# Sample positions by a repeating DMA read from DRAM instead of a TensorE product, clipped from SBUF

## The chip, the cores and the metric

The kernel runs on all eight NeuronCores of one Trainium2 chip. The batch of 64 elements is split by eight, so each core works on 8 elements of its own and no core talks to another. The metric is the device time of the slowest core in microseconds, lower is better.

## What is computed

One block of a transformer: an attention with sampled keys, then a mixture of eight experts of which two count. Cut to what matters:

```python
# x: 64 x 256 x 256, ctx: 64 x 120 x 256, H = 16 heads of HD = 16, NK = 5 samples for each query and head
xq = layernorm(x)
K, V, Qp = ctx @ Wk.T + bk, ctx @ Wv.T + bv, xq @ Wq.T + bq
off = (Qp @ Woff.T + boff)                                  # per query, head and sample
loc = mod(ref + off + query_index, length - 1)
ix = ((loc / (120 - 1) * 2 - 1 + 1) * 120 - 1) / 2          # a position among 120 keys
x0 = floor(ix); dx = ix - x0
sk = 0.5 * ((1 - dx) * K[x0] + dx * K[x0 + 1])              # outside of 0..119: zero
sv = 0.5 * ((1 - dx) * V[x0] + dx * V[x0 + 1])
attn = softmax(Qp / sqrt(HD) . sk)                          # over the 5 samples
x = x + (attn . sv) @ Wo.T + bo
h = layernorm(x)
w = softmax(h @ Wr.T + br); keep the two largest of 8, the others 0
x = x + sum_e w[e] * (h @ We[e].T + be[e])
```

## The kernel before

The interpolation is written as a product. For one sample position p and key row r the factor is clip = min(1, max(0, p - r + 1)), a ramp from 0 to 1; a matrix of these factors (128 rows of keys, one column for each query) times the *differences* of neighbouring rows of K and V gives the interpolated row. So for every position the number p has to stand in all 128 partitions.

A core goes through its 8 elements ("batches") one after another and overlaps them. The sampling of one batch is cut into 20 **units** (5 samples x 4 groups of heads). A unit has four heads of 256 queries, so its clip tile is 128x1024. Its way through the engines:

- **spread** (TensorE, L1292): four bf16 products of 128x256 with a table of zeros and ones (`spread`, a load of 1280 KB at the start). They add the three bf16 parts of the position (`ix_hi`, `ix_mid`, `ix_lo`, set by L734, L923, L739, L928 and carried to the tile `pos` by three DMAs of 40 KB, L528) and take the row number off. The result, p - r + 1, stands in `spread_ps`, one of two pairs of PSUM banks.
- **clip**: either VectorE in one step from PSUM (L856, max with 0 then min with 1), or ScalarE in two (L685 Relu(1 - v) from PSUM, L692 the same on its own result in SBUF). `direct(b)` says which: batches 0 and 1 give 10 of the 20 units to VectorE, the others 7. There are four `clip` buffers (`CB`).
- **gather** (TensorE, L1308): sixteen passes per pair of units into the one bank `gather_ps`; ScalarE copies it out (`gathered`, L699), GpSimd multiplies it by the queries (L624).

After the 20 units of a batch: scores (L1345), softmax, `weights` (L1329, which spreads the softmax over the rows, into bank `misc[0]`), the product with the values (VectorE L985), sums on GpSimd (L633), the output projection (L1359), the second layernorm, router, the choice of two experts and eight expert jobs (L1460, L1465) that VectorE (L1114, L1120) or ScalarE (L787) weigh. Batches with sampling ahead of them have one bank, `expert_ps`, for the jobs; the last three borrow three halves of `spread_ps` (`free_ps`).

The two experts are chosen on VectorE by small instructions: `max` of eight (L1078), `max_index` (L1084), a cast of the indices to f32 (L1088), four comparisons with a row of numbers (`picked`, L1094), a sum (L1102).

The order of work on each engine is a list written out by hand: `PLAN` (with changes for single batches in `DIFFER`) gives each stage its *moment*, counted in units from the start of its batch's sampling; batch b begins at moment 20 b. Every engine runs through the moments and issues what is due, in order. A wait on a semaphore therefore holds all that stands behind it on that engine. All DMAs are issued by SyncE (SP), from one queue, also in this order.

## Time and profile before

| | |
|---|---|
| time, median of 3 runs | 490.59 us (489.76 to 491.9) |
| the profiled execution's own time | 490.63 us |
| its span on the slowest core (core 6) | 488.6 us (cores: 482.7 to 488.6) |
| TensorE (PE) busy, matmuls | 408.9 us, 84% |
| VectorE (DVE) busy | 343.0 us, 70% |
| ScalarE (ACT) busy | 295.2 us, 60% |
| GpSimd (POOL) busy | 264.3 us, 54% |
| DMA: bytes moved, mean rate | 16.16 MB, 33 GB/s |
| mean granted TensorE clock, core 6 | 0.942 |

The span is the time between the first and the last instruction of that core; some 2 us lie around it. The busy time of an engine is a mean over very different parts: loads and set-up (to about 34 us), the first three batches of sampling, where no expert work exists yet (to about 148 us), four periods in which sampling, values and experts of different batches overlap (to about 372 us), and the end, in which the last sampling runs out (the last clip ends at 406 us) and the experts of the last three batches follow (to 489 us). The clip loop as a whole, from the first clip at 32 us to the last, is 374 us for 160 units, or 2.34 us for each.

### The profile page before, as it was taken

The page shows a single profiled execution, that of the slowest core. Times are in us where ns is not written, and L with a number is a line of the kernel's source. Part 1 is how long each engine was busy: PE and PEld are TensorE (multiplying, and loading weights), DVE is VectorE, ACT ScalarE, POOL GpSimd, SP SyncE. Part 2 cuts the span into 40 slices and gives each one's busy share as a digit, 9 for nine tenths or more (in the row PEclk, how much of TensorE's full clock was granted, in tenths as well). Part 3 has the DMA queues.
Part 4 walks back from the last instruction along what each step waited for, and adds up shares of the span by engine and source line. Part 5 has one row for each costly group of instructions (what it writes and reads, how often), then busy time and mean ns, then how long its engine had stood idle before and what let it go on. Part 6 is the DMA issues. An engine that isn't in the chain of part 4 may idle for free.

```text
span 488.6 us, 11072 instructions; the slowest of 8 cores (482.7 to 488.6 us)
## 1 busy us (share of the span) xinstructions
PE 408.9 (84%) x3440; PEld 256.9 (53%) x3440; DVE 343.0 (70%) x693; ACT 295.2 (60%) x427; POOL 264.3 (54%) x229
## 2 busy tenths in 40 slices
PE   1577879897989789888999799979987998978885
PEld 1343445453456446555665466535654665555663
DVE  1576857957886757788767768586577667889843
ACT  0349799996896567857865496947774673011110
POOL 2126665467646654659546736667447547427223
PEclk9989899999899889999998799989999798898979
DMA  7930010100010001000300002000200000010000
GB/s 188 343 85 1 5 40 5 50 23 1 17 61 1 2 1 53 23 2 2 97 0 3 2 5 60 3 1 1 59 8 23 7 27 1 1 54 22 2 21 21
DMA packets 16029, 16.16 MB, mean 33 GB/s; under 512 B 5230, under 2 KB 14862, under 8 KB 15718
## 3 DMA queue, kind: packets, MB, share of 16 engines
q1 hardware_dynamic: 15974, 15.47, 10.7%
q8 instruction: 29, 0.48, 0.4%
q14 instruction: 26, 0.21, 0.1%
HBM read 11.40 MB, written 2.10 MB: 28 GB/s over the span
## 4 chain that ended last, share of the span: by engine, by line
PE 51%; DVE 17%; issue 16%; ACT 9%; DMA 2%; POOL 1%; SPq 1%; DVEq 1%; ACTq 0%; POOLq 0%
PE gather_ps L1308 10%; PE expert_ps L1465 10%; PE spread_ps L1292 10%; PE spread_ps L1465 4%; DVE clip L856 3%; PE misc L1402 3%; PE misc L1359 3%; ACT clip L685 3%; DVE picked L1094 2%; ACT clip L692 2%; PE misc L1418 2%; PE expert_ps L1460 2%; PE misc L1345 2%; DVE prod_v L985 2%; PE misc L1329 2%
## 5 line engine op out<-in xcount | busy, mean ns | idle before, releaser
L624 POOL TENSOR_TENSOR prod_k<-gathered,q_il 128x512 f32<-128x512 f32 x80 | 103.9, 1303 | 86.8 <-ACT gathered L699 61.2
L685 ACT ACTIVATE clip<-spread_ps 128x1024 f32<-128x1024 f32 x98 | 100.8, 1028 | 33.7 <-PE spread_ps L1292 33.2
L1292 PE MATMUL spread_ps<-pos,spread 128*128 128x256 bf16 x640 | 97.7, 279 | 15.8 <-DVE clip L856 11.8
L692 ACT ACTIVATE clip<-clip 128x1024 f32<-128x1024 f32 x98 | 104.3, 1065 | 3.2
L633 POOL TENSOR_TENSOR sum_v<-sum_v,prod_v 128x512 f32<-128x512 f32 x56 | 73.3, 1316 | 46.6 <-DVE prod_v L985 46.4
L1308 PE MATMUL gather_ps<-clip,dkv 128*32 128x256 f32 x1280 | 90.4, 398 | 8.0 <-ACT clip L692 5.6
L856 DVE TENSOR_SCALAR clip<-spread_ps 128x1024 f32<-128x1024 f32 x62 | 75.2, 1213 | 19.8 <-PE spread_ps L1292 19.6
L1292 PEld LDWEIGHTS spread_ps<-pos,spread 128*128 128x128 bf16 x640 | 55.4, 100 | 62.3 <-issue 55.1
L699 ACT COPY gathered<-gather_ps 128x512 f32<-128x512 f32 x80 | 47.0, 587 | 28.8 <-PE gather_ps L1308 28.5
L1308 PEld LDWEIGHTS gather_ps<-clip,dkv 128*32 128x32 f32 x1280 | 34.6, 111 | 42.7 <-issue 30.8
L1465 PE MATMUL expert_ps<-we_hi,mx_lo 128*128 128x512 f32 x92 | 48.1, 523 | 0.0
L985 DVE TENSOR_TENSOR prod_v<-misc,gathered 128x512 f32<-128x512 f32 x56 | 38.3, 684 | 12.5 <-PE misc L1329 12.4
L1114 DVE SCALAR_TENSOR_TENSOR acc<-expert_ps,gate,acc 128x256 f32<-128x256 f32 x59 | 28.5, 483 | 21.3 <-PE expert_ps L1465 17.1
L1465 PE MATMUL expert_ps<-we_hi,mx_hi 128*128 128x512 f32 x92 | 38.8, 422 | 0.0
L1465 PE MATMUL expert_ps<-we_lo,mx_hi 128*128 128x512 f32 x92 | 38.8, 422 | 0.0
L1329 PE MATMUL misc<-pr_part,weigh 128*128 128x256 bf16 x140 | 28.0, 283 | 10.0 <-DVE prod_v L985 7.1
L641 POOL TENSOR_TENSOR stream<-stream,part 128x512 f32<-128x512 f32 x16 | 20.5, 1281 | 25.3 <-ACT part L787 24.9
L1460 PE MATMUL expert_ps<-be_rows,pick 96*128 96x512 bf16 x46 | 18.7, 406 | 7.2 <-DVE acc L1114 5.8
L1329 PEld LDWEIGHTS misc<-pr_part,weigh 128*128 128x128 bf16 x140 | 11.2, 99 | 23.4 <-issue 21.9
L1345 PE MATMUL misc<-prod_k,cons 128*32 128x160 f32 x512 | 23.4, 322 | 0.0
L1465 PEld LDWEIGHTS expert_ps<-we_hi,mx_hi 128*128 128x128 f32 x92 | 18.7, 204 | 4.5
L1465 PEld LDWEIGHTS expert_ps<-we_lo,mx_hi 128*128 128x128 f32 x92 | 18.9, 205 | 3.8
(140 smaller groups left out, 660.1 us busy)
## 6 DMA issues: line engine op xcount, KB each, us to landing
x_sb<-in_x SPq DMA_DIRECT2D x8, 256.0 KB, 3.1
gathered<-in_we SPq DMA_DIRECT2D x1, 2048.0 KB, 15.7
stream<-in_x SPq DMA_DIRECT2D x8, 256.0 KB, 2.9
out<-stream SPq DMA_DIRECT2D x8, 256.0 KB, 2.3
spread<-in_spread SPq DMA_DIRECT2D x1, 1280.0 KB, 8.9
ctx_sb<-in_ctx SPq DMA_DIRECT2D x8, 120.0 KB, 3.0
pr_part<-pr_parts SPq DMA_DIRECT2D x24, 40.0 KB, 1.9
wkv_sb<-in_wkv SPq DMA_DIRECT2D x1, 512.0 KB, 6.2
```

The source lines that it names most:

```text
L624: nc.gpsimd.tensor_tensor(prod_k[:, u:u + 2, :], gathered[b.par][:, u:u + 2, :], q, ALU.mult).then_inc(prod_k_done, 1)
L633: nc.gpsimd.tensor_tensor(s, s, prod_v[:, (m - HP) % VB, :], ALU.add).then_inc(sum_v_done[m % HP], 1)
L685: nc.scalar.activation(clip[:, u % CB, :], spread_ps[u % 2][:, :], ACT.Relu, bias=1.0, scale=-1.0).then_inc(relu_done, 1)
L692: nc.scalar.activation(c, c, ACT.Relu, bias=1.0, scale=-1.0).then_inc(cap_done, 1)
L699: nc.scalar.copy(flat(gathered[b.par][:, u:u + 2, :]), gather_ps[:, :]).then_inc(gathered_done, 1)
L856: nc.vector.tensor_scalar(clip[:, u % CB, :], spread_ps[u % 2][:, :], 0.0, 1.0, ALU.max, ALU.min).then_inc(direct_done, 1)
L985: nc.vector.tensor_tensor(into, weights_ps(b, m), flat(gathered[b.par][:, 2 * m:2 * m + 2, :]), ALU.mult).then_inc(prod_v_done, 1)
L1292: mm = nc.tensor.matmul(spread_ps[u % 2][:, j * Q:(j + 1) * Q], spread[:, h % HALF * NK + k, :], pos[b.par][:, h // HALF, :], start=True, ...
L1308: mm = nc.tensor.matmul(gather_ps[32 * j:32 * j + 32, u % 2 * Q:(u % 2 + 1) * Q], dkv[b.par][:, 32 * h:32 * h + 32], clip[:, u % CB, j * Q ...
L1329: mm = nc.tensor.matmul(weights_ps(b, m)[:, u % 2 * Q:(u % 2 + 1) * Q], weigh[:, u % HG, :], pr_part[:, :, u // HG, :], start=True, stop=True)
L1345: mm = nc.tensor.matmul(misc[1][32 * g:32 * g + 32, 0:NK * QR], score_w[:, g % 2, r, :], prod_k[:, :, r * QR:(r + 1) * QR].rearrange("p (k ...
L1465: mm = nc.tensor.matmul(job_ps(b, j), xs[:, d, t * P:(t + 1) * P], ws[:, d, EJ * c * OUT_D:EJ * (c + 1) * OUT_D], start=False, stop=(n == ...
```

## The change

The spread products go, with their table, the three bf16 parts and their DMAs. In their place:

- **store_ix** (SP): one DMA writes the 80x256 f32 positions of a batch to a small DRAM tensor `units_ix`. It is due at moment -6 of the batch, behind `position` (-6.25) on ScalarE.
- **fetch** (SP): for every unit, one DMA reads its 4 KB (1024 f32) from DRAM once for each of 128 partitions, into `clip`: 512 KB written, 160 such DMAs. It is due 5 moments ahead of its unit, into one of now eight `clip` buffers (`CB = 8`), and waits for the gather that read the buffer last.
- **bound** (VectorE, even units, 10 of 20 in every batch): two steps in place in SBUF, subtract a per-partition number then max with 0, then min with 1. **relu** and **cap** (ScalarE, odd units): the same two activations as before, both now from SBUF.
- The PSUM banks of `spread_ps` are shared out: two for `gather_ps`, two for `weights_ps`, two for `expert_ps`, so each of these is double; `misc` keeps its two. The last three batches' jobs use four banks.
- The choice of the two experts: `max_index`, the cast and the four comparisons go; a small copy (`chosen`) and two `match_replace` (`others`) come, and the gate is weight minus others.
- `head_weights` (three DMAs of 40 KB on SP that wait for the softmax parts) is due at 33.25 in all batches, where it was 32.5, and 21 to 22.5 in three of them. Nearly all other moments stay.

```diff
-STARTING = (0, 1)
-EARLY_DIRECT = (1, 3, 5, 7, 9, 11, 13, 15, 17, 19)
-DIRECT = (1, 4, 7, 10, 13, 16, 19)
-CB = 4
+HALVED = (1, 3, 5, 7, 9, 11, 13, 15, 17, 19)
+WHOLE = tuple(u for u in range(UNITS) if u not in HALVED)
+CB = 8
...
-    "spread": tuple(range(0, 20)), "relu": tuple(range(0, 20)), "ramp": tuple(range(0, 20)),
-    "cap": tuple(u + 0.75 for u in range(0, 20)),
+    "fetch": tuple(u - 5 for u in range(0, 20)), "bound": WHOLE, "relu": HALVED, "cap": tuple(u + 0.75 for u in HALVED),
...
-    "load": -40, "positions": -13.5, "head_weights": 32.5, "load_stream": 33, "store": 91.25,
+    "load": -40, "store_ix": -6, "head_weights": 33.25, "load_stream": 33.5, "store": 91.25,
...
+            def store_ix(b):
+
+                sp.wait_ge(ix_done, b.n + 1)
                 if b.has(2):
-                    sp.wait_ge(spread_full, UNITS * (b.n - 1))
...
+                    sp.wait_ge(gather_full, UNITS * (b.n - 1))
+                sp.dma_start(bass.AP(units_ix.tensor, b.par * UNITS * GH * Q, [[Q, HALF], [HALF * Q, UNITS // 2], [1, Q]]),
+                             ix[:, :]).then_inc(ix_stored[b.par], 16)
+
+            def fetch(b, u):
+
+                if u == 0:
+                    sp.wait_ge(ix_stored[b.par], 16 * (b.pair + 1))
+                if place(b, u) >= CB:
+                    sp.wait_ge(gather_full, place(b, u) + 1 - CB)
+                sp.dma_start(clip_of(b, u), bass.AP(units_ix.tensor, (b.par * UNITS + u) * GH * Q, [[0, P], [1, GH * Q]])
+                             ).then_inc(fetched[place(b, u) % CB], 16)
...
-            def unit(b, u):
-
-                dve.wait_ge(spread_full, UNITS * b.n + u + 1)
-                if b.has(1) or u >= CB:
-                    dve.wait_ge(gather_full, UNITS * b.n + u + 1 - CB)
-                nc.vector.tensor_scalar(clip[:, u % CB, :], spread_ps[u % 2][:, :], 0.0, 1.0, ALU.max, ALU.min
-                                        ).then_inc(direct_done, 1)
+            def bound(b, u):
+
+                unit_fetched(dve, b, u)
+                nc.vector.tensor_scalar(clip_of(b, u), clip_of(b, u), rowc(R_LOW), 0.0, ALU.subtract, ALU.max
+                                        ).then_inc(ramp_done, 1)
+                dve.wait_ge(ramp_done, whole(b, u) + 1)
+                nc.vector.tensor_scalar(clip_of(b, u), clip_of(b, u), 1.0, None, ALU.min).then_inc(bound_done, 1)
...
-            def top_index(b):
+            def choose(b):
                 dve.wait_ge(best_done, QT * (b.n + 1))
-                nc.vector.tensor_copy(seen[:, :], best[:, 0, 0:1])
+                nc.vector.tensor_copy(chosen[:, :, 0:TOP], best[:, :, 0:TOP]).then_inc(chosen_done, 1)
+
+            def leave_others(b):
+                dve.wait_ge(chosen_done, b.n + 1)
+                nc.vector.tensor_copy(seen[:, :], chosen[:, 0, 0:1])
                 for t in range(QT):
-                    nc.vector.max_index(best_i[:, t, :], best[:, t, :], weight[:, t, :]).then_inc(index_done, 1)
...
+                    nc.vector.match_replace(others[:, t, :], chosen[:, t, :], weight[:, t, :], 0.0).then_inc(others_done, 1)
...
-            def spread_out(b, u):
...
-                for j in range(GH):
-                    h = GH * g + j
-                    mm = nc.tensor.matmul(spread_ps[u % 2][:, j * Q:(j + 1) * Q], spread[:, h % HALF * NK + k, :],
-                                          pos[b.par][:, h // HALF, :], start=True, stop=True)
-                mm.then_inc(spread_full, 1)
...
-                if u % 2 == 0 and (b.has(1) or u >= 2):
-                    pe.wait_ge(gathered_done, UNITS // 2 * b.n + u // 2)
+                if u % 2 == 0 and pair >= 2:
+                    pe.wait_ge(gathered_done, pair - 1)
```

TensorE's queue in the second batch's sampling, at its positions and context products. Before:

```order
L1395 MATMUL misc<-xn_t,wpos 80x256 x2
L1292 MATMUL spread_ps<-pos,spread 128x256 x4
L1384 MATMUL misc<-cons,ctx_sb 128x128 x2
L1292 MATMUL spread_ps<-pos,spread 128x256 x4
L1308 MATMUL gather_ps<-clip,dkv 32x256 x8
L1292 MATMUL spread_ps<-pos,spread 128x256 x4
L1402 MATMUL misc<-wkv_sb,dctx_t 128x512
L1292 MATMUL spread_ps<-pos,spread 128x256 x4
L1308 MATMUL gather_ps<-clip,dkv 32x256 x8
```

And with the change, at the same place of TensorE's queue (L1322, L1311, L1329 and L1244 are the new line numbers of the positions, context, keys and gather products):

```order
L1322 MATMUL misc<-xn_t,wpos 80x256 x2
L1311 MATMUL misc<-cons,ctx_sb 128x128 x2
L1244 MATMUL gather_ps<-clip,dkv 32x256 x8
L1329 MATMUL misc<-wkv_sb,dctx_t 128x512
L1244 MATMUL gather_ps<-clip,dkv 32x256 x8
```

What moved: the rows of spread products between the others are gone, and the rest keeps its order.

VectorE's queue at the choice of experts of the first batch. Before:

```order
L1078 MAX best<-weight 128x8 x2
L1082 COPY seen<-best 128x1
L1084 MAX_INDEX best_i<-best,weight 128x8 x2
L1088 CAST best_f<-best_i 128x16
L1094 SCALAR_TENSOR_TENSOR picked<-cons,best_f,weight 128x8 x4
L985 TENSOR_TENSOR prod_v<-misc,gathered 128x512
L856 TENSOR_SCALAR clip<-spread_ps 128x1024
L1102 TENSOR_TENSOR gate<-picked 128x16
```

With the change, on VectorE from the clip ahead of that choice on (L831 and L834 are the two steps of `bound`, L951 is the product with the values):

```order
L831 TENSOR_SCALAR clip<-clip,cons 128x1024
L834 TENSOR_SCALAR clip<-clip 128x1024
L1035 TENSOR_TENSOR weight<-expd,m_inverse 128x2x8
L1042 COPY seen<-weight 128x1
L1044 MAX best<-weight 128x8 x2
L1048 COPY chosen<-best 128x2x2
L1052 COPY seen<-chosen 128x1
L1054 MATCH_REPLACE others<-chosen,weight 128x14 x2
L951 TENSOR_TENSOR prod_v<-weights_ps,gathered 128x512
L1061 TENSOR_TENSOR gate<-weight,others 128x16
```

What moved: each clip of VectorE is now a pair, there are ten pairs in a batch, and the choice is shorter.

SP's queue in the middle of the kernel, with the change (L519 is store_ix, L528 fetch, L538 head_weights, L549 and L490 loads of x, L493 of ctx, L543 the store of a result):

```order
L519 DMA units_ix<-below 8x10x256
L528 DMA clip<-units_ix 128x1024 x6
L490 DMA x_sb0<-in_x 128x2x256
L493 DMA ctx_sb0<-in_ctx 120x256
L528 DMA clip<-units_ix 128x1024 x12
L543 DMA out_0<-stream0 128x2x256
L528 DMA clip<-units_ix 128x1024 x2
L538 DMA pr_part<-pr_parts 16x8x160 x3
L549 DMA stream0<-in_x 128x2x256
```

Before, the same stretch of SP's queue held only the small DMAs:

```order
L528 DMA pos<-ix_hi 40x2x256
L528 DMA pos<-ix_mid 40x2x256
L528 DMA pos<-ix_lo 40x2x256
L543 DMA out<-stream 128x2x256
L538 DMA pr_part<-pr_parts 16x8x160 x3
L549 DMA stream<-in_x 128x2x256
```

What moved: 20 fetches of 512 KB for each batch stand between the other DMAs, one behind another, and a wait of any of those holds the fetches behind it.

## Rows read from the trace of the kernel before

**Rows 1.** Page, part 4: shares of the chain that ended last, by line.

```profile
PE gather_ps L1308 10%; PE expert_ps L1465 10%; PE spread_ps L1292 10%; PE spread_ps L1465 4%; DVE clip L856 3%; PE misc L1402 3%; PE misc L1359 3%; ACT clip L685 3%; DVE picked L1094 2%; ACT clip L692 2%; PE misc L1418 2%; PE expert_ps L1460 2%; PE misc L1345 2%; DVE prod_v L985 2%; PE misc L1329 2%
```

**Rows 2.** Windows: stretch, length, busy time by engine (instructions), granted clock, DMA share, GB/s.

```profile
34.00:148.00 114.00, 95.95 (x1004) 54.28 (x1002) 84.41 (x117) 98.95 (x137) 70.12 (x56) 0.97 0.08 22
148.00:372.00 224.00, 201.84 (x1814) 129.25 (x1813) 161.45 (x335) 155.87 (x225) 134.10 (x115) 0.95 0.06 18
204.00:262.00 58.00, 53.25 (x508) 34.59 (x509) 44.22 (x90) 44.00 (x64) 37.99 (x32) 0.97 0.07 21
372.00:489.00 117.00, 96.27 (x568) 62.94 (x566) 81.77 (x201) 32.51 (x55) 55.04 (x46) 0.89 0.06 19
```

**Rows 3.** Windows of line L1292 alone (spread, PE and its weight loads).

```profile
34.00:148.00 114.00, 36.84 (x252) 21.41 (x252) 0.97 0.08 22
148.00:372.00 224.00, 50.94 (x330) 28.34 (x328) 0.95 0.06 18
```

**Rows 4.** Windows of L856 alone: units clipped by VectorE.

```profile
34.00:148.00 114.00, 32.80 (x28) 0.97 0.08 22
148.00:372.00 224.00, 35.15 (x29) 0.95 0.06 18
```

**Rows 5.** Windows of L685 alone: units clipped by ScalarE, first step.

```profile
34.00:148.00 114.00, 36.03 (x35) 0.97 0.08 22
148.00:372.00 224.00, 55.52 (x54) 0.95 0.06 18
```

**Rows 6.** Windows of L1094 alone (VectorE, comparisons that pick the experts).

```profile
148.00:372.00 224.00, 10.82 (x16) 0.95 0.06 18
372.00:489.00 117.00, 4.61 (x16) 0.89 0.06 19
```

**Rows 7.** Groups by shape: operation, count, busy us, mean ns, idle before it.

```profile
L692 ACT ACTIVATE clip<-clip 128x1024 f32<-128x1024 f32 x98 | 104.3, 1065 | 3.2
...
L928 DVE SCALAR_TENSOR_TENSOR ix_lo<-ix_mid,cons,rest 80x256 bf16<-80x256 bf16 x8 | 6.2, 773 | 5.5 <-ACT ix_mid L739 5.5
...
L923 DVE SCALAR_TENSOR_TENSOR rest<-ix_hi,cons,below 80x256 f32<-80x256 bf16 x8 | 4.6, 570 | 5.9 <-ACT ix_hi L734 5.9
...
L1088 DVE CAST best_f<-best_i 128x16 f32<-128x16 uint32 x8 | 3.7, 458 | 0.6
```

**Rows 8.** VectorE's tensor_scalar lines from SBUF to SBUF: duration ns min/median/max.

```profile
L1177 DVE TENSOR_SCALAR prod_v<-gathered x4: 677/688/1794, 34.0 to 51.9; 128x1024 uint32<-128x1024 uint32 x4
...
L1039 DVE TENSOR_SCALAR upper<-mx_t x8: 410/746/1501, 148.8 to 466.0; 128x512 uint32<-128x512 uint32 x8
...
L875 DVE TENSOR_SCALAR xn<-x_sb,moments,rstd x16: 401/414/1359, 9.5 to 298.3; 128x256 f32<-128x256 f32 x16
```

**Rows 9.** Groups by shape of VectorE's tensor_scalar lines from SBUF to SBUF.

```profile
L875 DVE TENSOR_SCALAR xn<-x_sb,moments,rstd 128x256 f32<-128x256 f32 x16 | 9.3, 618 | 1.8 <-POOL rstd L583 1.8
L1028 DVE TENSOR_SCALAR part<-stream,m_moments,m_rstd 128x256 f32<-128x256 f32 x16 | 8.6, 582 | 1.2 <-POOL m_rstd L590 1.1
...
L1039 DVE TENSOR_SCALAR upper<-mx_t 128x512 uint32<-128x512 uint32 x8 | 6.4, 800 | 9.9 <-ACT mx_t L768 9.9
...
L887 DVE TENSOR_SCALAR upper<-xn_t 128x512 uint32<-128x512 uint32 x8 | 4.6, 575 | 0.0
```

**Rows 10.** Timeline from 34 us: start, duration, engine and line.

```profile
34.89 2.37 POOL L652 TENSOR_TENSOR we_lo<-gathered,prod_v 128x1024 fp32r<-128x1024 f32 x1 [8.48 <-DVE prod_v L1177]
...
36.01 1.79 DVE L1177 TENSOR_SCALAR prod_v<-gathered 128x1024 uint32<-128x1024 uint32 x1
```

**Rows 11.** Group of GpSimd's commonest operation.

```profile
L624 POOL TENSOR_TENSOR prod_k<-gathered,q_il 128x512 f32<-128x512 f32 x80 | 103.9, 1303 | 86.8 <-ACT gathered L699 61.2 <-PE misc L1345 22.2 <-DVE prod_v L985 3.1
```

**Rows 12.** Window 14 to 26 us of the loads: rate, and a DMA by itself (issues).

```profile
14.00:26.00 12.00, 7.45 (x20) 4.10 (x20) 7.77 (x26) 3.50 (x8) 1.87 (x3) 1.00 1.00 334
...
x_sb<-in_x SPq DMA_DIRECT2D x8, 256.0 KB, 3.1
```

321 lines of the change are left out of this document (121 added, 200 removed).

## The prediction, made before the changed kernel was run

> **What bounds the kernel now.** I read the chain that ended last first, then the windows by stage, then the groups of the lines that the change touches. The chain lies on TensorE (PE) for most lines: gather 10%, experts 10%, spread 10% [rows 1]. The windows say where it is the limit. In the first three periods of sampling (34 to 148 us) ScalarE is the fullest engine, 98.95 of 114 us or 87%, with PE at 84% and VectorE at 74%. In the four full periods (148 to 372 us) PE is the fullest, 201.84 of 224 us or 90%, VectorE stands at 161.45 (72%), ScalarE at 155.87, GpSimd at 134.10 [rows 2]. The highest share that any engine reaches over a whole period is PE's 53.25 of 58 us, 92% [rows 2]; I take that as the share at which an engine is the bound. DMA is busy for 6 to 8% [rows 2]. So the change takes work from the bound of the middle part. The question is what it gives to VectorE and to the DMA engines.
>
> **PE.** The spread products were 36.84 us of the first stretch and 50.94 us of the second [rows 3]. PE falls to 59.1 of 114 and 150.9 of 224 us, 52% and 67%: it is no bound any more. The double banks for gather, weights and experts take waits from it too; at that share they earn nothing of their own.
>
> **ScalarE.** It clipped 35 units in the first stretch and 54 in the second, VectorE 28 and 29 [rows 4, 5]. A step from SBUF takes 1065 ns against 36.03/35 = 1029 ns from PSUM [rows 5, 7], so a unit costs 2.13 us. With every second unit it has 32 of some 64 and 42 of some 84: in the first stretch 98.95 - 36.0 - 35 x 1.065 + 32 x 2.13 = 93.8, in the second 155.9 - 55.5 - 54 x 1.065 + 42 x 2.13 = 132.4 us. Neither is a bound.
>
> **VectorE, the step that decides.** A unit cost 32.80/28 = 1.17 us or 35.15/29 = 1.21 us from PSUM [rows 4]. The new one has two steps from SBUF to SBUF. The nearest row to the second step is L1177, a tensor_scalar of the same 128x1024 f32 words: 677 ns at least [rows 8]. L1039, of 512 columns, takes 410 [rows 8], so a column costs (677 - 410)/512 = 0.52 ns and 256 columns would take 277. L875, of 256 columns with two numbers for each partition, takes 401 [rows 8], so such a number costs some 62 ns. The first step has one (R_LOW): 739 ns. A unit is 1.42 us by itself.
>
> It is not by itself. The same lines have a maximum that is about 1.1 us above their minimum [rows 8], and the timeline shows why: L1177 begins at 36.01 us while a GpSimd operation runs from 34.89 for 2.37 us, to 37.26; it ends at 37.80, 0.54 us behind that end [rows 10]. So such a VectorE operation waits for a running GpSimd operation. GpSimd is busy for 60 to 62% of both stretches [rows 2], with operations of 1.30 us [rows 11]. The mean wait, mean minus minimum, is 0.22 us for L875, 0.18 for L1028, 0.17 for L887 and 0.39 for L1039 [rows 8, 9] (L1028 has the form of L875, L887 that of L1039); over their 48 instructions 0.22 us. I take 0.22 for each step, since most instructions of that kind show about it: 1.86 us for a unit. The ends are 0 and 0.39: 1.42 to 2.20 us.
>
> That a running GpSimd operation holds VectorE is also in the Trainium skill (SBUF — State Buffer, "Who interferes with whom"): the ports are an exclusive lock, held for a whole instruction. An estimate from that rule is 0.6 x 1.30 / 2 = 0.39 us for each step. The trace's mean of 0.22 is smaller, and I go by the trace.
>
> VectorE in the first stretch: 84.4 - 32.8 + 32 x 1.86 = 111.1, less ix_rest and ix_low of three batches, 3 x (0.57 + 0.77) = 4.0 [rows 7]: 107.1 us. At 92% that is 116.4 us for what now takes 114: **+2.4 us**. In the second stretch: 161.5 - 35.2 + 42 x 1.86 = 204.4, less 4 x 1.34 = 5.4, less the comparisons, 10.8 [rows 6], less four times the cast (0.46 [rows 7], for which a small copy comes, some 0.15): 187.0 us, against 132 and 151 of the others. At 92%, 203.3 us for 224: **-20.7 us**. VectorE replaces PE as the bound. The two match_replace stand where the two max_index stood, and I give them the same price.
>
> **The end.** From 372 us on, 13 units of sampling are left; PE loses about 7 us there and VectorE gains about as much. The comparisons are 4.61 us for four batches [rows 6], 1.15 each, and the gate waits for them. With the cast, 1.4 us for a batch; for the last two I count them on the chain, and 2 us for the rest of the stretch (PE's banks): **-5 us**.
>
> **The start.** The position of the first batch now goes to DRAM and back, two DMAs in a row, where three small DMAs did. A load of 256 KB by itself lands 3.1 us after its issue [rows 12]. Against this stand two small splits and the 1280 KB table, 3.9 us at the 334 GB/s at which the loads run [rows 12]. I count **0**.
>
> **SP's queue.** Of what a fetch stands behind, store_ix waits for a position due at -6.25 while the fetches run 5 moments ahead, and head_weights and the stores wait for work of earlier moments. With eight buffers these waits are covered; if the cover were gone, a fetch that comes late costs VectorE or ScalarE the whole delay.
>
> **DMA.** A unit is 524,288 bytes. At the 334 GB/s that the 16 engines reach when they are full, with all eight cores loading [rows 12], that is 1.57 us, 251 us for 160 and 100 us for the 64 units of the first stretch, less than the 116 above: hidden. This is the upper bound of the rate; that 128 reads of the same 4 KB run at it is shown nowhere. The lower bound is one DMA at a time: 3.1 us for 256 KB and 0.78 for 256 KB more, 3.9 us for a unit. I take the upper one, since up to eight fetches are in flight, as the loads at the start are.
>
> The Trainium skill has a rule against this step: DMA: Bandwidth & Descriptors, "Latency and other measured facts", gives 103 GB/s where the rows read by the partitions lie large powers of two apart, so that all streams hit the same place in step; a repeated source would be such a case at worst. By an estimate from that figure a unit would take 5.1 us, the loop 814 us and the kernel over 900. No row here shows it.
>
> **Sum.** 490.6 + 2.4 - 20.7 - 5 = 467.3 us, made against the profiled execution's own 490.63, which is the median's 490.59 as well. With a unit at 1.42 us the VectorE terms become 93.0/0.92 = 101.1 (-12.9) and 168.5/0.92 = 183.2 (-40.8): 432 us, but the early part would then be at the DMA's 100 us and ScalarE, at 93.8/0.92 = 102, and the hand-written order was made for PE as the bound, so I put the low end at 445. The case's own range is 445 to 485.
>
> **Rivals.**
> - *The repeated read is slow.* The clip loop runs from 32 to 406 us, 374 us or 2.34 us for a unit. From 2.37 us (221 GB/s) on the kernel is slower than before. Half-way between the bounds, 2.74 us, the loop takes 438 us, and of the -5 of the end I keep -3: 490.6 + 64 - 3 = 552 us; at 3.0 us 594; at the lower bound of 3.9 us 738. For it: no such read is in the trace, and the need is high, 20 fetches in 38 us early on, 276 GB/s on each of eight cores. Against it: 334 GB/s is reached in bursts by all cores. Chance 0.31.
> - *VectorE and GpSimd block each other.* With 2.20 us for a unit (L1039's wait) VectorE has 118.0 and 201.3 us, at 92% 128.3 (+14.3) and 218.8 (-5.2): 490.6 + 14.3 - 5.2 - 5 = 495 us; with GpSimd's own delay, up to 510. It decides above some 0.37 us of wait for a step. For it: GpSimd is busy for 60%, and 160 such steps come, the second of each pair right behind the first, where a GpSimd operation that waited may go ahead. Chance 0.14.
> - *Nothing moves.* PE is relieved, but chains across engines (scores, softmax, position, DVE's order) set the period, and the time stays within 0.5%: 488 to 493. For it: ScalarE, not PE, is the fullest for the first 114 us. Chance 0.08.
> - *More is freed.* The waits for GpSimd stay rare: 435 to 445. Chance 0.05.
>
> **How the numbers follow.** The forecast has 0.42, and its time, 467, is the predicted one. The range of 445 to 590 leaves out the last case and the part of the first rival above 3.0 us a unit, some 0.15, so it holds 0.8. A measurement of this kernel tells 0.5%, 2.5 us, from no change. Faster by over that: 0.42 + 0.05 + 0.03 (a part of the second rival, which may end a little better) = 0.50; within it 0.09; slower 0.41.
>
> **What would show it.** Right: no L1292 rows; VectorE above 85% between 34 and 372 us, its new steps at 0.74 and 0.68 us at least and 0.9 to 1.0 in the mean; PE near 67%; a fetch lands some 3.5 us after its issue and nobody waits for it; the period is 51 us in place of 56. Wrong: VectorE and ScalarE wait for the DMA of clip, the DMA share is near 1 and a unit takes over 2.37 us; or the steps' mean is above 1.1 us; or the clip loop ends at 406 us as before, with all engines less busy.

## The result, and the profile after

The changed kernel takes **514.94 us** (median of 4 runs, 514.81 to 518.56) where the kernel before took 490.17 us beside it on the same chip (489.56 to 491.9): ratio 1.0517, 95% interval 1.0464 to 1.0571, so 5% slower. The prediction was 467 us, faster. The profiled execution took 514.81 us with a span of 513.2 us, 24.6 us longer than the 488.6 us of before.

The page, parts 1, 4 and 5 (shares of the span; then line, engine, operation, tiles, count, busy us, mean ns, idle before it and its releaser), answers [rows 1, 7, 11]:

```profile
PE 368.8 (72%) x2800; PEld 215.1 (42%) x2800; DVE 420.5 (82%) x741; ACT 265.9 (52%) x375; POOL 302.3 (59%) x229
...
DVE 33%; PE 23%; issue 21%; DMA 11%; ACT 4%; POOL 3%; SPq 2%; DVEq 1%; POOLq 0%; ACTq 0%
...
L1244 PE MATMUL gather_ps<-clip,dkv 128*32 128x256 f32 x1280 | 108.5, 447 | 85.7 <-DVE clip L834 53.2
L626 POOL TENSOR_TENSOR prod_k<-gathered,q_il 128x512 f32<-128x512 f32 x80 | 120.2, 1510 | 69.0 <-ACT gathered L698 48.0
...
L685 ACT ACTIVATE clip<-clip,cons 128x1024 f32<-128x1024 f32 x80 | 92.2, 1152 | 39.3 <-DMA clip<-units_ix 39.1
...
L834 DVE TENSOR_SCALAR clip<-clip 128x1024 f32<-128x1024 f32 x80 | 93.2, 1165 | 8.5
...
L831 DVE TENSOR_SCALAR clip<-clip,cons 128x1024 f32<-128x1024 f32 x80 | 77.0, 963 | 22.5 <-DMA clip<-units_ix 22.4
```

PE fell from the bound to 72% and VectorE took its place at 82%. A unit on VectorE costs 963 + 1165 = 2.13 us, not 1.86. GpSimd's query product grew from 1303 ns [rows 11] to 1510.

The windows, in the columns and stretches of [rows 2], and then the same work batch by batch (from the eviction of one batch's queries, L728, to the next):

```profile
34.00:148.00 114.00, 66.13 (x622) 28.23 (x622) 88.44 (x110) 79.65 (x101) 67.09 (x44) 0.78 0.91 271
148.00:372.00 224.00, 178.96 (x1411) 107.19 (x1412) 205.70 (x358) 135.26 (x194) 156.93 (x115) 0.85 0.67 209
...
29.00:82.00 53.00, 26.66 (x197) 9.68 (x196) 37.85 (x45) 35.49 (x42) 29.52 (x17) 0.70 0.90 266
82.00:123.00 41.00, 26.04 (x259) 12.66 (x259) 29.94 (x43) 29.60 (x40) 16.32 (x13) 0.80 0.90 253
123.00:170.00 47.00, 30.33 (x272) 13.77 (x272) 40.41 (x57) 29.01 (x40) 33.28 (x24) 0.82 0.81 242
170.00:385.00 215.00, 173.14 (x1406) 105.81 (x1408) 199.97 (x351) 129.48 (x187) 150.05 (x109) 0.88 0.69 216
```

The start of that eviction marks each batch well in every kernel. Where the time went reads off these starts in ScalarE's timelines (L745 before, L728 after; us):

```
batch                    0     1      2      3      4      5      6      7    end of span
before                 31.1  70.2  102.3  144.0  200.5  251.8  307.2  360.7  488.6
after                  29.1  82.0  123.2  170.3  223.2  279.1  331.2  384.5  513.2
```

**Up to batch 3: 26.3 us lost. From batch 3 to 7: 216.7 against 214.2 us, 2.5 us won where 20.7 were expected. The end: 127.9 against 128.7 us, nothing won.** In the middle VectorE is busy for 199.97 of 215 us, 93%. In the three early periods nothing is full: VectorE has 37.85 + 29.94 + 40.41 = 108.2 of 141 us (77%), ScalarE 94.1, PE 83.0, and the DMA engines stand at 0.81 to 0.90.

The 26.3 us come from three places: the first period takes 52.9 us for 39.1 (+13.8), the second 41.2 for 32.1 (+9.1), the third 47.1 for 41.7 (+5.4), and 2.0 us come off since the first batch starts earlier. So half of the loss lies in the first period. There PE's clock was lower too. The first period of the kernel before, then its gather products in both kernels (before, changed):

```profile
31.00:70.00 39.00, 30.60 (x290) 17.50 (x291) 28.07 (x33) 34.13 (x45) 24.86 (x17) 0.94 0.06 16
```

```profile
L1308 PE MATMUL gather_ps<-clip,dkv 128*32 128x256 f32 x166 | 11.3, 384 | 5.2 <-ACT clip L692 4.7 <-ACT gathered L699 0.3
```

```profile
L1244 PE MATMUL gather_ps<-clip,dkv 128*32 128x256 f32 x168 | 17.9, 523 | 23.3 <-DVE clip L834 12.9 <-ACT clip L691 10.4
```

A mean granted clock of 0.94 became 0.70, between its two levels of 2.4 and 1.2 GHz, and the same product takes 523 ns for 384.

Who waits for whom (releaser; us in all, times, longest), first over the whole span, then for SyncE's queue:

```profile
PE gather_ps L1244 <- DVE clip L834: 53.2, 35, 4.4
ACT gathered L698 <- PE gather_ps L1244: 50.0, 33, 5.0
...
ACT clip L685 <- DMA clip<-units_ix: 39.1, 26, 5.1
PE gather_ps L1244 <- ACT clip L691: 32.1, 25, 3.4
```

```profile
DVE clip L831 <- DMA clip<-units_ix: 22.4, 10, 4.8
```

```profile
SPq L527 <- PE gather_ps L1244: 234.6, 84, 10.6
...
SPq L536 <- DVE pr_parts L939: 27.4, 7, 6.6
```

ScalarE and VectorE wait 39.1 and 22.4 us for fetched units, of which 22.6 and 22.4 us lie before 170 us. The issues of the two stretches 34 to 148 and 148 to 372 us (count, KB each, median us from issue to landing) show why:

```profile
clip<-units_ix SPq DMA_DIRECT2D x51, 512.0 KB, 10.8
...
clip<-units_ix SPq DMA_DIRECT2D x80, 512.0 KB, 6.3
```

The prediction had 3.5 us for such a landing. With eight buffers and 10.8 us a fetch, a buffer that PE frees is of use again only after the landing and two clipping steps.

One place shows SyncE's queue at work, by its timeline and ScalarE's:

```profile
101.98 6.21 SPq L538 DMA_DIRECT2D pr_part<-pr_parts  x3
108.24 0.57 SPq L549 DMA_DIRECT2D stream<-in_x  x1
108.97 0.70 SPq L519 DMA_DIRECT2D units_ix<-below  x1
109.77 4.80 SPq L528 DMA_DIRECT2D clip<-units_ix  x6
```

```profile
116.04 1.15 ACT L685 ACTIVATE clip<-clip,cons 128x1024 f32<-128x1024 f32 x1 [5.08 <-DMA clip<-units_ix]
```

SyncE stands at the head weights for 6.2 us; the fetch behind them is issued at 109.77 us, and ScalarE, which needs it, stands for 5.08 us.

### The profile page after: what moved, and what is told of

It is laid out like the page before. It is cut to its first block, busy times and chain, and to the rows that moved or that the text cites. A ratio compares the mean times of both kernels' runs of the same rounds, so it can differ in the third digit from the quotient of the medians.

```text
span 513.2 us, 9747 instructions; the slowest of 8 cores (502.7 to 513.2 us)
## 1 busy us (share of the span) xinstructions
PE 368.8 (72%) x2800; PEld 215.1 (42%) x2800; DVE 420.5 (82%) x741; ACT 265.9 (52%) x375; POOL 302.3 (59%) x229
## 4 chain that ended last, share of the span: by engine, by line
DVE 33%; PE 23%; issue 21%; DMA 11%; ACT 4%; POOL 3%; SPq 2%; DVEq 1%; POOLq 0%; ACTq 0%
DMA clip<-units_ix 9%; DVE clip L831 8%; PE gather_ps L1244 6%; PE expert_ps L1391 4%; DVE prod_v L951 3%; DVE clip L834 2%; PE gather_ps L1391 2%; DVE acc L1073 2%; PE weights_ps L1256 2%; ACT clip L691 2%; PE misc L1272 2%; PE misc L1286 2%; DMA bq_il_sb<-in_bq_il 1%; POOL sum_v L635 1%; DVE sum_v L966 1%
## 5 line engine op out<-in xcount | busy, mean ns | idle before, releaser
L1244 PE MATMUL gather_ps<-clip,dkv 128*32 128x256 f32 x1280 | 108.5, 447 | 85.7 <-DVE clip L834 53.2
L685 ACT ACTIVATE clip<-clip,cons 128x1024 f32<-128x1024 f32 x80 | 92.2, 1152 | 39.3 <-DMA clip<-units_ix 39.1
L834 DVE TENSOR_SCALAR clip<-clip 128x1024 f32<-128x1024 f32 x80 | 93.2, 1165 | 8.5
L1244 PEld LDWEIGHTS gather_ps<-clip,dkv 128*32 128x32 f32 x1280 | 37.0, 119 | 141.2 <-issue 133.9
L831 DVE TENSOR_SCALAR clip<-clip,cons 128x1024 f32<-128x1024 f32 x80 | 77.0, 963 | 22.5 <-DMA clip<-units_ix 22.4
L691 ACT ACTIVATE clip<-clip 128x1024 f32<-128x1024 f32 x80 | 84.9, 1061 | 3.3 <-ACT clip L685 0.4
L951 DVE TENSOR_TENSOR prod_v<-weights_ps,gathered 128x512 f32<-128x512 f32 x64 | 43.1, 679 | 1.5 <-PE weights_ps L1256 1.4
L1256 PE MATMUL weights_ps<-pr_part,weigh 128*128 128x256 bf16 x160 | 35.2, 309 | 7.5 <-DVE prod_v L951 4.6
L1286 PE MATMUL misc<-wo_sb,sum_v 128*128 128x256 f32 x64 | 20.6, 458 | 10.6 <-DVE sum_v L966 10.6
L1256 PEld LDWEIGHTS weights_ps<-pr_part,weigh 128*128 128x128 bf16 x160 | 11.5, 106 | 32.9 <-issue 31.8
L1329 PE MATMUL misc<-wkv_sb,dctx_t 128*128 128x512 f32 x32 | 22.2, 795 | 3.4 <-ACT dctx_t L717 3.4
L1391 PEld LDWEIGHTS expert_ps<-we_hi,mx_lo 128*128 128x128 f32 x104 | 22.2, 213 | 5.4 <-issue 2.1
```

The costliest lines, as they stand in the source:

```text
L685: nc.scalar.activation(clip_of(b, u), clip_of(b, u), ACT.Relu, bias=rowc(R_RAMP), scale=-1.0).then_inc(relu_done, 1)
L691: nc.scalar.activation(clip_of(b, u), clip_of(b, u), ACT.Relu, bias=1.0, scale=-1.0).then_inc(cap_done, 1)
L831: nc.vector.tensor_scalar(clip_of(b, u), clip_of(b, u), rowc(R_LOW), 0.0, ALU.subtract, ALU.max).then_inc(ramp_done, 1)
L834: nc.vector.tensor_scalar(clip_of(b, u), clip_of(b, u), 1.0, None, ALU.min).then_inc(bound_done, 1)
L951: nc.vector.tensor_tensor(into, weights_ps[m % 2][:, :], flat(gathered[b.par][:, 2 * m:2 * m + 2, :]), ALU.mult).then_inc(prod_v_done, 1)
L1244: mm = nc.tensor.matmul(gather_ps[u // 2 % 2][32 * j:32 * j + 32, u % 2 * Q:(u % 2 + 1) * Q], dkv[b.par][:, 32 * h:32 * h + 32], clip_of(b ...
```

## The experiments

The kernels of a group ran on one chip beside the kernel before (e1 to e4, two runs each and six of e4; e5 to e8, e9 to e11, e12 with e13, e14 with e15, e16 with e17, four or five each), whose own median was 490.3 to 492.8 us there. The starts are those of one profiled core, so 1 to 2 us of them say nothing. All results first, with the starts of batches 1, 3 and 7 (us) and the middle's mean period, (batch 7 - batch 3)/4:

```
kernel                     us     ratio to before [95%]        b1      b3      b7    period
before                   490.2                                70.2   144.0   360.7   54.2
after                    514.9   1.0517 [1.0464, 1.0571]      82.0   170.3   384.5   53.6
e1_small_fetch           513.7   1.0455 [1.0399, 1.051]       82.6   168.6   381.8   53.3
e2_distinct_rows         510.5   1.0391 [1.0335, 1.0446]      82.0   165.9   382.0   54.0
e3_pool_small            467.2   0.9509 [0.9447, 0.9571]      83.7   166.2   346.1   45.0
e4_choice_only           477.9   0.9731 [0.9697, 0.9766]      70.2   144.2   349.7   51.4
e5_no_fetch              508.9   1.0344 [1.0291, 1.0397]      84.0   164.8   378.0   53.3
e6_no_fetch_pool         440.2   0.8952 [0.8912, 0.8993]      83.0   147.1   322.0   43.7
e7_act_more              508.5   1.0355 [1.0306, 1.0404]      82.9   171.6   379.0   51.9
e8_late_heads            514.0   1.0440 [1.0385, 1.0496]      84.9   170.4   384.3   53.5
e9_before_pool_small     462.5   0.9418 [0.937, 0.9466]       71.8   142.5   342.6   50.0
e10_strided              518.5   1.0555 [1.0511, 1.0599]      83.9   176.0   389.5   53.4
e11_late_experts         537.9   1.0977 [1.0919, 1.1035]     104.0   193.3   407.8   53.6
e12_one_step             475.5   0.9680 [0.9622, 0.9737]      82.7   164.6   355.3   47.7
e13_old_choice           519.6   1.0584 [1.0528, 1.0639]      83.0   169.8   387.7   54.5
e14_late_copies          514.7   1.0495 [1.0439, 1.0551]      83.3   171.8   383.7   53.0
e15_first_small          516.0   1.0508 [1.0457, 1.056]       82.2   171.8   384.8   53.3
e16_small_one_copies     452.4   0.9196 [0.9156, 0.9236]      75.9   144.5   327.0   45.6
e17_one_and_copies       480.0   0.9740 [0.9693, 0.9787]      78.4   167.7   358.7   47.8
```

**Are the fetches the bound? e1, e2, e5.** My theory after the first reading was that the transfers set the early part.

e1:
```diff
+                cols = GH * Q if place(b, u) < CB else GH * Q // 4
-                sp.dma_start(clip_of(b, u), bass.AP(units_ix.tensor, ..., [[0, P], [1, GH * Q]])
+                sp.dma_start(clip_of(b, u)[:, 0:cols], bass.AP(units_ix.tensor, ..., [[0, P], [1, cols]])
```


> The changed kernel (514.9 us), but from the ninth unit on each fetch moves only the first quarter of its columns (128 KB in place of 512 KB); the clip steps still work on all 1024 columns, so three quarters of them hold old numbers. Theory A (the DMA engines are the bound of the first 120 us, 2.0 us for a unit at 264 GB/s, and VectorE of the rest): the part from 34 to 154 us shortens by 10 to 20 us, the middle stays at some 60 us for a period, total 495 to 505 us, and nobody waits for the DMA of clip. Rival B (VectorE with GpSimd is the bound from the start, and the DMA is late only because nobody asks earlier): 511 us or more.

e2:
```diff
-                sp.dma_start(clip_of(b, u), bass.AP(units_ix.tensor, (b.par * UNITS + u) * GH * Q, [[0, P], [1, GH * Q]])
+                sp.dma_start(clip_of(b, u), bass.AP(x.tensor, u % 4 * P * GH * Q, [[GH * Q, P], [1, GH * Q]])
```


> The changed kernel, but each fetch reads 128 different rows of 4 KB from the input x (512 KB in a row of DRAM) in place of one row 128 times; the clip factors are then not those of the positions. If the repeated source is what makes the read slower than the 334 GB/s of the first loads: the early part runs at 1.6 to 1.7 us a unit for the DMA, a fetch lands in some 4 to 5 us in place of 7.7, total 498 to 506 us. If only the bytes count: the same rate of about 265 GB/s at a share near 0.9, total 513 to 517 us.

Window 34 to 148 us of e1 and e2, and e1's landing there:

```profile
34.00:148.00 114.00, 67.97 (x622) 28.44 (x622) 89.42 (x111) 79.12 (x101) 65.45 (x44) 0.75 0.48 102
```

```profile
34.00:148.00 114.00, 70.10 (x632) 30.56 (x632) 93.57 (x114) 81.04 (x105) 71.34 (x45) 0.75 0.86 280
```

```profile
clip<-units_ix SPq DMA_DIRECT2D x51, 128.0 KB, 9.4
```

With a quarter of the bytes the DMA share halves to 0.48, but 1.3 us of 515 come back (513.7, the rival's 511 or more), and a fetch still takes 9.4 us to land (10.8 when whole). So it isn't the bytes. Distinct rows in place of one repeated row move 280 GB/s at a share of 0.86 where the repeated row moves 271 at 0.91; that is worth 4.4 us at most (510.5, between the two expectations). The repeated read is a little slow, and nowhere near the 221 GB/s at which the rival of the prediction began.

e5:
```diff
                 if place(b, u) >= CB:
-                    sp.wait_ge(gather_full, place(b, u) + 1 - CB)
+                    return
...
-            eng.wait_ge(fetched[place(b, u) % CB], 16 * (place(b, u) // CB + 1))
+            eng.wait_ge(fetched[place(b, u) % CB], 16)
+            if place(b, u) >= CB:
+                eng.wait_ge(gather_full, place(b, u) + 1 - CB)
```


> The changed kernel, in which only the first eight units are fetched; from the ninth on nothing is fetched, and the first clipping step of a unit waits instead until the products that last read its buffer are through (the positions are left out, so the attention's values are wrong). Theory (time from a fetch's issue to its landing, 10 us at the median in the early batches, is what bounds the early batches, and eight buffers don't cover it): the starts of the query evictions come every 33 to 36 us from 30 to 140 as in the kernel before, which gives back some 26 us; in the middle VectorE stays over 90% busy and only 1 to 2 us a batch come back; total 478 to 488 us. Rival 1 (the early batches are bound by VectorE's and ScalarE's steps, or by TensorE's lower clock, not by the landing): early starts at 82, 123, 170 as in the changed kernel, total 508 to 515. Rival 2 (VectorE's steps themselves are long since the DMA writes the same memory): the steps' mean falls from 963 and 1165 ns to under 800 and 900, and the middle falls to 46 us a batch: total below 460.

508.9 us: without any later fetch only 6 us come back, and batch 3 starts at 164.8. **My theory fell**: the landing alone doesn't set the early part, and in the middle (period 53.3) the fetches by themselves cost next to nothing. The second rival fell too: with hardly a fetch beside them the two steps still take 958 and 1186 ns in the mean (963 and 1165 with the fetches), so it isn't the DMA's writing that lengthens them.

**Do VectorE and GpSimd hold each other? e3, its control e9, e6, e10.**

e3 and e9, in either kernel:
```diff
-                nc.gpsimd.tensor_tensor(prod_k[:, u:u + 2, :], gathered[b.par][:, u:u + 2, :], q, ALU.mult
+                n = Q if b.n == 0 else 8
+                nc.gpsimd.tensor_tensor(prod_k[:, u:u + 2, 0:n], gathered[b.par][:, u:u + 2, 0:n], q[:, :, 0:n], ALU.mult
...
-                s = sum_v[:, m % HP, :]
-                nc.gpsimd.tensor_tensor(s, s, prod_v[:, (m - HP) % VB, :], ALU.add).then_inc(sum_v_done[m % HP], 1)
+                s = sum_v[:, m % HP, 0:16]
+                nc.gpsimd.tensor_tensor(s, s, prod_v[:, (m - HP) % VB, 0:16], ALU.add).then_inc(sum_v_done[m % HP], 1)
```


> The changed kernel, but GpSimd's product with the queries (from the second batch on) and its sums of values work on 8 of each 256 columns, so most of its time goes; the scores and values are wrong for it. Theory of the lock (a running GpSimd operation holds VectorE's steps from SBUF, 2.13 us a unit where it would be 1.42): the steps' means fall to about 0.75 and 0.70 us, VectorE's busy time by 60 to 80 us of 420, the middle periods from 60 to about 50 us, total 475 to 485 us. Rival (VectorE is late for other reasons, the order and the DMA): the means fall, but the total stays above 505 us.

> The kernel before with the same cut of GpSimd's work as e3_pool_small (query product from batch 1 on 8 columns, value sums on 16; that part of the computation is left out). It is the control to e3, where this cut gave 47.7 us. Theory (what was lost in the middle of the changed kernel is VectorE and GpSimd lengthening each other; before, the clipping steps read from PSUM and GpSimd is hardly in VectorE's way): the cut gives much less here, 5 to 20 us: 471 to 486 us, and the clipping step's mean stays at its 1.2 us. Rival (GpSimd's own work is what bounds both kernels): it gives some 45 us here too, 440 to 450 us.

The same cut gives 47.7 us in the changed kernel (467.2, better than the theory's 475 to 485) and 28 in the kernel before (462.5 us, more than the 5 to 20 of the theory and less than the rival's 45). So GpSimd's work holds up both kernels, and the changed one by some 20 us more. Through whose waits the 28 us pass no row here shows. VectorE's two steps in e3:

```profile
L835 DVE TENSOR_SCALAR clip<-clip 128x1024 f32<-128x1024 f32 x80 | 73.8, 923 | 8.5
...
L832 DVE TENSOR_SCALAR clip<-clip,cons 128x1024 f32<-128x1024 f32 x80 | 64.5, 807 | 33.4 <-DMA clip<-units_ix 33.2
```

Their means fall from 963 and 1165 ns to 807 and 923, not to the 750 and 700 of the theory: GpSimd's other work, and its whole products in the first batch, are still there. The durations (ns min/median/max) of both steps in the changed kernel, then of the second in e3:

```profile
L831 DVE TENSOR_SCALAR clip<-clip,cons x80: 644/745/2832, 33.2 to 430.5; 128x1024 f32<-128x1024 f32 x80
```

```profile
L834 DVE TENSOR_SCALAR clip<-clip x80: 693/1562/2653, 34.1 to 431.4; 128x1024 f32<-128x1024 f32 x80
```

```profile
L835 DVE TENSOR_SCALAR clip<-clip x80: 693/694/2653, 34.3 to 387.2; 128x1024 f32<-128x1024 f32 x80
```

The second step takes 693 ns when it is free, and in e3 that is its median too. In the changed kernel the median is 1562 ns: more than half of the second steps wait some 0.87 us. The first step, at 963 in the mean over a median of 745, waits 0.22 us; the second, at 1165 in the mean over its free 693, waits 0.47, twice that. A piece of both timelines of the changed kernel, VectorE, then GpSimd, shows one:

```profile
211.72 0.74 DVE L831 TENSOR_SCALAR clip<-clip,cons 128x1024 f32<-128x1024 f32 x1
212.57 1.59 DVE L834 TENSOR_SCALAR clip<-clip 128x1024 f32<-128x1024 f32 x1
```

```profile
211.29 1.21 POOL L585 TENSOR_TENSOR rstd<-var_eps,pows 128x2 f32<-128x2 f32 x1
211.95 3.35 POOL L626 TENSOR_TENSOR prod_k<-gathered,q_il 128x512 f32<-128x512 f32 x2
```

GpSimd's products run from 211.95 to 215.30 us; the first step passes in 0.74, the second, at 212.57, ends at 214.16. Other short lines are hit in the same way: "below", 80x256, the same operation in both kernels:

```profile
L912 DVE TENSOR_SCALAR below<-rest,lens x8: 332/346/2253, 22.7 to 335.0; 80x256 f32<-80x256 f32 x8
```

```profile
L888 DVE TENSOR_SCALAR below<-rest,lens x8: 349/1360/1379, 22.3 to 362.6; 80x256 f32<-80x256 f32 x8
```

Its median goes from 346 to 1360 ns with nothing changed but its neighbours.

e6 is e3 and e5 together.

> The changed kernel without fetches from the ninth unit on (as in e5_no_fetch) and with GpSimd's query product (from batch 1) and value sums cut to 8 or 16 of 256 columns (as in e3_pool_small); both parts of the computation are left out. Theory (two bounds of their own: the landing early, GpSimd's and VectorE's mutual lengthening in the middle): early 33 to 36 us a batch as in e5, middle under the 45 us of e3, since e3 had the DMA queues at 0.87 to 0.91 and its waits up: 40 us; total 467 less 26 less 4 x 4 = about 425 us, 415 to 435. Rival (the two share one cause, so that removing the second brings little more): within 10 us of the lower of e3 (467) and e5.

440.2 us. Batch 3 starts 23.2 us earlier than in the changed kernel, where e3 alone gave 4.1 and e5 alone 5.5. Early on **two limits stand side by side**, the fetches' landing and VectorE with GpSimd, and taking one away shows the other. A single removal understated both. But this holds for the second and third period alone: they fall from 41.2 and 47.1 us to 29.9 and 34.2. The first stays at 52.3 (52.9), where the first eight fetches are as they were and GpSimd's products of the first batch are whole.

e10:
```diff
-                nc.vector.tensor_scalar(clip_of(b, u), clip_of(b, u), 1.0, None, ALU.min).then_inc(bound_done, 1)
+                c = clip_of(b, u).rearrange("p (a two) -> p two a", two=2)
+                nc.vector.tensor_scalar(c, c, 1.0, None, ALU.min).then_inc(bound_done, 1)
```
(and the first step in the same way)

> The changed kernel, complete, with VectorE's two clipping steps reading and writing the same tile in another order of the columns (all even ones, then all odd ones). The shortest steps of the changed kernel take 644 and 693 ns for 1024 columns, 0.65 ns a column. Theory (the fast form of these steps is what GpSimd and VectorE take turns for): in this order the steps take a steady 1.1 us, GpSimd's query product falls from a mean of 1510 to under 1350 ns, VectorE's unit is 2.2 to 2.3 us instead of 2.13, spread narrowly; VectorE's other work gets no longer; total 500 to 525 us. Rival 1 (the order changes nothing in how the steps run): shortest step 640 to 700 ns as before, total 512 to 518 us. Rival 2 (the steps keep their waits and get longer on top): unit 2.8 us or more, total over 540 us.

The shortest first step is 649 ns and the second's mean 1165, as without the edit: the order of the columns doesn't change how a step runs, so this edit tells nothing of the waits (its 3.5 us more lie in the early part). Whether a slower kind of step would wait less is open.

**Is VectorE the bound in the middle? e12, e7.**

e12:
```diff
-                nc.vector.tensor_scalar(clip_of(b, u), clip_of(b, u), rowc(R_LOW), 0.0, ALU.subtract, ALU.max
-                                        ).then_inc(ramp_done, 1)
-                dve.wait_ge(ramp_done, whole(b, u) + 1)
-                nc.vector.tensor_scalar(clip_of(b, u), clip_of(b, u), 1.0, None, ALU.min).then_inc(bound_done, 1)
+                nc.vector.tensor_scalar(clip_of(b, u), clip_of(b, u), rowc(R_LOW), rowc(R_RAMP), ALU.max, ALU.min
+                                        ).then_inc(bound_done, 1)
```


> The changed kernel with VectorE's clipping in a single step, the value bounded between two row constants, and without the second step (the shift and the cap at 1 are left out, so that the values of VectorE's units are off by a constant). Theory (VectorE's time sets the pace of the middle, DMA doesn't): 10 steps of 1.165 us plus 0.1 us of gap leave each batch's VectorE, 49.6 of 53.5 us busy; GpSimd also loses ten partners to wait for. The middle falls to 43 to 47 us a batch, where the transfers (0.67 of the time now) come near to their 0.9; the early part gives 3 to 6 us in all. Total 470 to 482 us. Rival (the work turns to another bound at once: ScalarE's row, or a fetch's landing as in e3): middle 49 us or more a batch, total 490 to 505.

475.5 us, and 5.9 us a batch in the middle (53.6 to 47.7): yes. The single step takes 815 ns in the median and 1140 in the mean, so its own wait is 0.33 us; a unit falls by 0.99 us, ten of them by 9.9, of which 5.9 show. At 47.7 us the DMA share is 0.80 and VectorE stands at 86%:

```profile
148.00:372.00 224.00, 189.42 (x1664) 115.68 (x1662) 191.91 (x366) 149.89 (x213) 172.97 (x130) 0.92 0.80 244
```

e7:
```diff
-HALVED = (1, 3, 5, 7, 9, 11, 13, 15, 17, 19)
+HALVED = (0, 2, 3, 5, 6, 8, 9, 11, 12, 14, 15, 17, 18)
```


> The changed kernel, complete, with 13 units of a batch clipped by ScalarE and 7 by VectorE instead of 10 and 10. Theory (VectorE, busy 92% from 204 to 264 us, sets the middle's pace): its work falls by 3 x 2.13 = 6.4 us a batch, ScalarE's rises by 3 x 2.2 = 6.6 us from 35 of 53 us; the middle's 53.5 us a batch fall to about 48, four batches give 20 us; the early part stays, since the landing of the fetches bounds it; total 490 to 500 us. Rival (ScalarE's instructions stand in one row and its evictions of the gathered tiles now wait behind more clipping steps that wait for a fetch): no gain, 510 to 520 us.

508.5 us. VectorE falls from 205.70 to 182.43 of 224 us and ScalarE rises to 164.19, but the period falls only to 51.9. Both the theory's size and the rival missed: three units moved free VectorE of 6.4 us a batch, and 1.7 show. Why so few stays open. Between 148 and 372 us no engine is full now (VectorE 81%, ScalarE 73%, PE 80%), and PE waits for VectorE's clips longer than before, 31.8 us against 20.4, while its waits for ScalarE's clips didn't grow (6.8 us against 8.4). So the rival's reason, ScalarE's row, isn't what these waits show.

**What holds the early part? e8, e11, e14, e15, e16, e17.**

e8:
```diff
-"head_weights": 33.25
+"head_weights": 34.75
```


> The changed kernel, complete, with the three transfers of the head weights due 1.5 moments later in SyncE's row, behind one or two more fetches. Theory (SyncE stands up to 6.6 us at the parts of the probabilities, with fetches queued behind it that have a free buffer): one or two fetches a batch are issued some 3 to 6 us earlier, the waits of ScalarE of 5 to 10 us behind it shrink by 1 to 3 us in each batch: 500 to 510 us. Rival 1 (the fetches behind it have no free buffer yet, so nothing moves): 512 to 517. Rival 2 (the products with the head weights become late and VectorE and TensorE wait for them): 517 to 530.

The time stays (514.0 us), as the first rival said, but not for its reason. Behind the head weights six fetches went out back to back at 109.77 us, so free buffers weren't what they lacked. What stands next in SyncE's queue is the store of the positions, and its wait for ScalarE grew, in the changed kernel and in e8:

```profile
SPq L516 <- ACT below L721: 17.6, 2, 10.5
```

```profile
SPq L516 <- ACT below L721: 34.0, 8, 10.6
```

In e8 SyncE goes on with that store at 106.91 us and issues the next fetch at 107.69, where it was 109.77. So the place of the head weights isn't worth much by itself: the next wait in the queue takes its turn.

e11:
```diff
-            load([(we_sb, we)], we_loaded)
-            load(moe_loads, moe_loaded)
...
+                if place(b, u) == CB - 1:
+                    load([(we_sb, we)], we_loaded)
+                    load(moe_loads, moe_loaded)
```


> The changed kernel, complete, with the loads of the expert weights (2 MB) and of the tables beside them issued behind the first eight fetches. In the changed kernel the first fetch is issued at 27 us and lands at about 43 us, and the first products start at 48 us, where the kernel before has its second query eviction at 70 and this one at 82 us. Theory (the expert weights stand ahead of the first fetches in the DMA queue, and the start loses 8 to 12 us by this): the first fetch lands before 36 us, the second query eviction comes at 72 to 76 us, total 505 to 509 us. Rival (the eight fetches of 512 KB behind each other take the time, 2 us each, or the work that then waits for the late expert weights takes it back): second eviction at 80 us or later, total 512 to 518 us.

23 us worse, beyond both expectations, and the line that shows why is VectorE's in the stretch 26 to 95 us:

```profile
L1112 DVE CAST be_rows<-prod_k 96x512 bf16<-96x512 f32 x1 | 0.4, 422 | 25.7 <-DMA prod_k<-in_be 25.7
```

VectorE's row holds the splitting of the expert biases ahead of its first clip, so it stood 25.7 us for a small table behind eight fetches and 2 MB.

e14:
```diff
-        "gather_out": (2.5, 4.75, 6.75, 9.5, 10.5, 12.25, 14.5, 16.5, 18.5, 20.5), "xn_split": -16,
+        "gather_out": (3.25, 5.25, 7.25, 9.5, 11.25, 13.25, 15.25, 17.25, 19.25, 20.5), "xn_split": -16,
```


> The changed kernel, complete, with ScalarE's copies of the gathered tiles in the first batch moved behind the first step of the next unit that it clips. In the changed kernel ScalarE, from 57 to 73 us, repeats: step 1.15 us, step 1.06, wait 0.90 to 1.34 for TensorE's products of the unit just clipped, copy 0.59; 4.0 us for two units. Theory (this order, not the transfers, sets the first batch): seven of ten such waits go, about 1.2 us each, and the second query eviction comes at 72 to 75 us in place of 82; 7 to 9 us in all: 505 to 509. Rival (the copies' place doesn't matter, as the next unit's fetch or VectorE's units come no earlier): second query eviction at 80 us or later, 512 to 518 us.

e15 (batch 0's first eight fetches; the rest of these tiles is set to 0 at the start):
```diff
+                cols = GH * Q if place(b, u) >= CB else Q
-                sp.dma_start(clip_of(b, u), bass.AP(units_ix.tensor, ..., [[0, P], [1, GH * Q]])
+                sp.dma_start(clip_of(b, u)[:, 0:cols], bass.AP(units_ix.tensor, ..., [[0, P], [1, cols]])
```


> The changed kernel with the first eight fetches of 256 columns instead of 1024 (the other columns of these eight tiles are zeros, so part of the positions of eight units is left out); all later fetches are whole. In the changed kernel the clipping steps wait for the transfers at 33, 37, 42, 47 and 51 us (VectorE) and 34, 40, 45 and 52 us (ScalarE), 17 us in all up to 53 us. Theory (the landing of the first eight, some 2 us apart, costs the first 20 us of the loop): the eight units are through 6 to 10 us earlier, the second query eviction comes at 72 to 76 us, total 505 to 509 us. Rival (what is won there is lost again at the ninth fetch, or ScalarE's row sets the pace anyway): second query eviction at 79 us or later, total 511 to 518 us.

e16 is e5, e12, e14 and e15 at once, e17 is e12 and e14.

> The changed kernel with everything at once that can hold the first period: the first eight fetches of 256 columns and no fetch after them (as in e15 and e5), VectorE's clipping in one step (as in e12), ScalarE's copies of the first batch behind the next step (as in e14). The positions, the shift and the cap are left out. Theory (several limits stand side by side in the first period, the landing up to 53 us, then VectorE's row with GpSimd, then ScalarE's order): with all gone the second query eviction comes at 64 to 71 us, as early as in the kernel before (70), and the middle at 43 us a batch; total 435 to 450 us. Rival (something else that none of these touches, the position's round trip through DRAM or a product that waits, sets it): second query eviction at 78 us or later.

> The changed kernel with all fetches whole, VectorE's clipping in one step (as in e12; the shift and the cap are left out) and ScalarE's copies of the first batch behind the next step (as in e14). Theory (with VectorE and ScalarE both relieved only the fetches are left): the second query eviction comes at 73 to 79 us, and total is 3 to 8 us below e12's 475: 467 to 473. Rival (the transfers alone suffice to keep the first period at 53 us): second query eviction at 81 to 84 us, total 473 to 478.

e14 and e15 move nothing by themselves (batch 1 at 83.3 and 82.2 us). All four at once bring batch 1 to 75.9, between the theory's 71 and the rival's 78, and batch 3 to 144.5, where the kernel before has 144.0; the total, 452.4, is just above the theory's 450. That is again side by side: of the 14 us that the first period is too long, 7 go with these four. e17 has batch 1 at 78.4 but loses it again by batch 3 (167.7), and ends at 480.0, 4.5 us behind e12, a total outside both expectations.

Some 6 us of the first period are left, and **their cause stays open**. The landing isn't ruled out, for these runs hardly took it away. The fetches of e15 issued between 26 and 34 us, and VectorE's wait for fetches between 29 and 82 us in e15 and in e16:

```profile
clip<-units_ix SPq DMA_DIRECT2D x7, 128.0 KB, 8.6
```

```profile
DVE clip L837 <- DMA clip<-units_ix: 9.4, 5, 2.6
```

```profile
DVE clip L839 <- DMA clip<-units_ix: 9.0, 4, 4.2
```

A quarter of the bytes still lands 8.6 us after its issue (11.9 when whole), and VectorE still waits 9.4 and 9.0 us of its 12.5. What makes so small a fetch land so late no run shows. The other candidate that no run separates is PE's clock: in the first period of e16 it is 0.70 as well, and a gather product takes 518 ns. ScalarE is the fullest engine there, at 34.04 of 46 us.

**What is each half of the change worth? e4, e13.**

e4, the kernel before with only the new expert choice; e13 is the reverse, the changed kernel with the old choice:
```diff
-                    nc.vector.max_index(best_i[:, t, :], best[:, t, :], weight[:, t, :]).then_inc(index_done, 1)
...
-                nc.vector.tensor_copy(best_f[:, :, :], best_i[:, :, :]).then_inc(float_done, 1)
...
-                        nc.vector.scalar_tensor_tensor(picked[:, t, k, :], iota, best_f[:, t, k:k + 1], weight[:, t, :],
-                                                       ALU.is_equal, ALU.mult).then_inc(picked_done, 1)
+                nc.vector.tensor_copy(chosen[:, :, 0:TOP], best[:, :, 0:TOP]).then_inc(chosen_done, 1)
...
+                    nc.vector.match_replace(others[:, t, :], chosen[:, t, :], weight[:, t, :], 0.0).then_inc(others_done, 1)
```


> The kernel before, with one part of the change: the experts are chosen with a small copy and two match_replace, in place of two max_index, a cast and four comparisons. As I predicted it, the choice is on the chain of the last batches and takes 1.4 us less for each, and VectorE's relief in the middle is hidden behind TensorE: 485 to 488 us. Rival (hidden nearly everywhere, since the gate's wait is covered by other work): 489 to 490.5 us.

> The changed kernel, complete, with the kernel before's way of choosing the two experts (index, conversion, four masked products on VectorE) in place of the new one. Theory 1 (the choice's gain in the kernel before came from the shorter chain at the end of a batch and in the last two batches, and it is additive): 526 to 531 us, so that the rest of the change costs 37 us with either choice. Theory 2 (in the changed kernel VectorE is the bound, so that each of its microseconds counts: four products of some 1.2 us a batch less the two steps that go, 8 times some 3.5 us): 535 to 545 us. Rival (the new choice's own steps, a copy of 664 ns and a difference of 712 ns, wait for GpSimd so that there is no gain here): 513 to 518 us.

e4 takes **477.9 us, 2.7% faster than before, and is the fastest complete kernel of the study**; both expectations (485 to 488, and 489 to 490.5) had too little. Beside the new clipping the same edit gives 4.7 us (519.6 - 514.9; 3.3 by the ratios, whose intervals overlap), and all three expectations for e13 missed. The rows of VectorE show part of the reason: the new choice's copy and difference in the changed kernel, the same in e4, and the old choice's comparisons in the kernel before and in e13:

```profile
L1048 DVE COPY chosen<-best 128x4 f32<-128x4 f32 x8 | 4.5, 568 | 0.5
L1061 DVE TENSOR_TENSOR gate<-weight,others 128x16 f32<-128x16 f32 x8 | 3.8, 478 | 0.9 <-DVE others L1054 0.9
```

```profile
L1095 DVE TENSOR_TENSOR gate<-weight,others 128x16 f32<-128x16 f32 x8 | 3.4, 424 | 0.2 <-DVE others L1088 0.2
L1082 DVE COPY chosen<-best 128x4 f32<-128x4 f32 x8 | 3.2, 402 | 0.5
```

```profile
L1094 DVE SCALAR_TENSOR_TENSOR picked<-cons,best_f,weight 128x8 f32<-128x8 f32 x32 | 15.4, 542 | 0.4
```

```profile
L1060 DVE SCALAR_TENSOR_TENSOR picked<-iota,best_f,weight 128x8 f32<-128x8 f32 x32 | 11.0, 405 | 0.8
```

The new lines are a little dearer beside the new clipping (8.3 us for 6.6 in e4), but the larger part is that the old comparisons were cheaper there, 11.0 us for 15.4. With the index, the cast and the sum or difference counted in, the choice takes 14 us of VectorE's work off in the kernel before and 9 in the changed one. The rest of the way from 13.7 us of time to 4.7 has no row.

So the sampling half of the change costs, by the ratios, 5.8% or about 29 us with the old choice, or 514.9 - 477.9 = 37 with the new.

## Why the prediction was wrong, point by point

- **PE.** It was relieved, but of less than stated: 178.96 us of work in the middle, not 150.9. The granted clock fell there from 0.95 to 0.85 and early from 0.97 to 0.78 while PE's busy share fell, and a gather product takes 447 ns for 398, in the first period 523 for 384. PE's share of the chain fell from 51% to 23%, so it is no bound, as stated; but its dearer products lie on the chain too, and what the clock costs no run separates.
- **ScalarE.** 79.65 and 135.26 us against 93.8 and 132.4: not a bound, as stated.
- **VectorE's unit, the term that failed in the middle.** "I take 0.22 for each step" held for the first step (0.22 over its median of 745 ns; mean minus minimum, as the prediction took it, is 0.32) and not for the second (0.47 by either). The free costs were right: 745 and 693 ns in place of 739 and 677. The mean wait of other lines, most of which don't stand right behind one of their kind, was the wrong row to take it from. The rest of VectorE's lines grew too ("below" by 1 us). The work was 205.7 us in the stretch from 148 to 372 instead of 187.0, with 42 x (2.11 - 1.86) = 10.5 from the steps and 8.2 from other lines. The rule of 92% was right: 205.70/224 is 92%, but it takes the same 224 us as before, not 203.
- **The early part, the term that failed most.** VectorE's work from 29 to 170 us is 108.2 us where 107.1 was worked out. The step that failed is the division by 92%, with nothing beside it for the wait on a fetch: the busy share is 77%. +2.4 us stated, +26.3 measured. In the second and third period the fetches' landing and the steps that wait for GpSimd set the pace side by side: e6 takes away both, and they fall by 24 us, more than the 14.5 they had lost (the cut of GpSimd's work alone takes 3 us off them in the kernel before, e9). Of the 13.8 us of the first period e6 gives back under 1 and e16 7; the cause of the rest stays open. Candidates are the landing of the first eight fetches, which e16 still has, and PE's clock.
- **The start.** 0 stated. The first batch's query eviction came 2.0 us earlier, and the first clip 1.3 us later (33.2 us for 31.9). What the sum has no term for is the landing of the first eight fetches, 11.9 us after issue in the median.
- **SP's queue and the buffers.** "With eight buffers these waits are covered" and "3.5 us after its issue" were wrong: 10.8 us early and 6.3 in the middle, with 61.5 us of waits. The price by itself is small (e5: 6 us), beside the other it is 27 (e6 against e3: 467.2 to 440.2).
- **DMA.** The bytes were priced right enough (271 GB/s at a share of 0.91 would be 298 at a full share, an estimate of 1.76 us a unit in place of 1.57), but a rate was read where a latency was wanted. The rival "the repeated read is slow" failed: e2 gives it 4.4 us. The estimate from the Trainium skill's 103 GB/s (DMA: Bandwidth & Descriptors, "Latency and other measured facts") has no part here: repeated rows ran at 271 GB/s.
- **The end.** -5 stated, +0.8 measured.
- **The choice.** Some 16 us of the sum came from it: (10.8 + 4 x 0.31)/0.92 = 13.1 in the middle and 2 x 1.4 at the end. e4 gives 13.7 alone, e13 4.7 beside the rest. The copy that was put at 0.15 us takes 0.57 in the mean in the changed kernel, and the old comparisons, counted at their length of before, are shorter there (e13). That e4 comes near the 16 is luck: the sum had it for a kernel bound by VectorE, and the expectation for e4 was 3 to 6 us.
- **The rival "VectorE and GpSimd block each other"** was the right mechanism, at 2.13 us a unit, with 495 to 510 us for 514.9; it lacked the landing beside it. Its own remark, that the second step stands right behind the first and a GpSimd operation that waited may go ahead, fits the medians (693 alone, 1562 beside GpSimd) and the piece of both timelines; who goes first is seen in that one place only. The estimate of 0.39 us a step worked out from the Trainium skill's rule (SBUF — State Buffer, "Who interferes with whom") lies near the 0.35 us mean of both steps; I had set it aside for a mean over lines that stand alone in the row.

## What to carry to other kernels

A clipping step that moves from PSUM to SBUF isn't only priced by its length: count what it meets on GpSimd, and count a step that stands right behind another of its kind by the longer wait. Before a work sum is divided by a busy share, ask for the latency of every buffer loop beside it; with two limits of like length the share falls to 77% and single removals (4 and 5 us) don't add up to the pair (23). Read in the trace of an experiment whether it took away what it was built to take away: fetches of a quarter of the bytes landed nearly as late. And time the small edit of a bundle by itself: here it was the only part that gained.

## What the runs showed that I hadn't expected

- A fetch of 128 KB in place of 512 KB lands hardly sooner early on, 9.4 against 10.8 us in the median, at half the DMA share; in the middle 3.8 against 6.3.
- Cutting the columns of GpSimd's products gives 28 us in the kernel before, whose PE was 90% busy: the share of an engine over a stretch didn't tell that GpSimd was on its path. A new expert choice that takes some 2.4 us of VectorE's row off each batch in the middle takes 2.8 us off each period there (54.2 to 51.4), though VectorE stood at 72%.
- The granted clock is lower where PE waits more: 0.97 to 0.78 in the early stretch, as low in e5 (0.75), where hardly a transfer runs. So the transfers by themselves don't cause it.
